# One stationary tile for the high and the low part of a router's gate in a fused Mamba and mixture-of-experts kernel

## The chip, the cores and the metric

The kernel runs on one core of a Trainium2 chip. The metric is the device time of one execution in microseconds. Before the change three runs took 1786.15, 1787.10 and 1788.11 us, a median of 1787.1 us.

## The reference

The input x is 32 sequences of 512 tokens with 256 features, in float32. Each token is layer-normalised, and two branches are added to x:

```python
xn = _layernorm(x, axis=-1)
x = x + _L0_attn_ref(xn, ...) + _L0_ffn_ref(xn, ...)
```

The first branch is a Mamba block: a projection to 2 x 512 features, a causal convolution of four taps, silu, a projection to B, C and dt (64 + 64 + 1 columns), the state recurrence, a gate and a projection back to 256 features. The second branch is a router with eight experts, of which each token uses the best one:

```python
logits = xt @ gate_w + gate_b
sel = jnp.argmax(jax.nn.softmax(logits, axis=-1), axis=-1)
out = expert_w[sel] applied to the token, plus expert_b[sel]
```

Only the argmax of the logits counts, so they have to be exact enough not to swap two experts. (The third line above is shortened; the reference computes all experts and multiplies by a one-hot row.)

## The kernel before, in words

A pair is two sequences, 1024 tokens, eight blocks of 128 (`QB`). There are 16 pairs. The program is written as a software pipeline of `step(n, ...)`: one step does the second half of pair n (scan levels, products, output) and the first half of pair m = n + 1 (turn of xn, input projection, convolution, logits, exponents, routing). Each engine has its own `step` with its work in an order written out by hand, and semaphores between them count instructions. The first, second and last three steps stand outside a loop of two steps per turn (`Fori`); within the loop PE returns to the loop's start five times. After the 16 pairs the tokens lie in DRAM sorted by expert, and 136 tiles of 128 tokens are multiplied with their expert's weights (lines 593 to 610 and 1092 to 1098, 1176).

Exact products are made of float32r parts: a matrix is split into a high and a low part, and the product is high x high, high x low and low x high, summed in PSUM. For the router, xn is turned once per pair into `xt_hi` and `xt_lo` (features in partitions, tokens along the free axis), as halves `k` of 128 features. `gate_hi` and `gate_lo` are stationary tiles of 128 x 128 with eight columns in use and zeros in the others. `logits(m, ab)` (line 431) does six matmuls of 512 columns for sequence `ab`: three products for each of two feature halves. It leaves 8 logits for 512 tokens in partitions 0 to 7 of a PSUM bank.

ScalarE then copies these eight rows to `lgt` and adds the bias `gb` (in `staged`, line 619). Later `turn_logits(m)` (line 445) turns them, with each 128-token block of `lgt` as the stationary tile and the 8 x 8 identity as the moving one, so that a token's eight logits stand beside each other; VectorE takes the maximum, ranks and counts from there (`route_count`).

Around these, PE does in this order (in `step`): the product with the state for the first sequence (`product_y(n, 0, c)`, line 509), the turn of xc for the second sequence (`turn_xc`, line 471), the two `logits`, `product_y(n, 1, 0)` and `(n, 1, 1)`, the token products (`token_products`, line 422), `product_y(n, 1, 2)` and `(n, 1, 3)`, the turn of C (`turn_states`, line 438), `turn_logits`, the turn of B, and the exponents (line 457) with the output products (line 525) between them. The stage banks, two of them, are shared by the turn of xc, logits, token products, turns and exponents: a stage waits until ScalarE has copied the one two before it.

At the start SP issues the load of x, six small loads that count on `small_loaded` (lines 295 to 297), then w_in and the large ones. VectorE clears both gate tiles and fills eight columns of each (lines 1013 to 1020).

Of the kernel before, what the change touches and what calls it, by code (L numbers as in the profile page):

```python
# [7 lines left out]
P = 128  # L8
F32 = mybir.dt.float32
F32R = mybir.dt.float32r  # L10
# [3 lines left out]
ALU = mybir.AluOpType  # L14
ACT = mybir.ActivationFunctionType
# [3 lines left out]
L = 512  # L19
# [4 lines left out]
E = 8  # L24
KB = L // P
QB = 2 * KB
KD = DM // P
# [2 lines left out]
MAPS = LEVELS + 2  # L30
XS_W = DM + 1
NO_TOKEN = 1 << 20

PROJ = 2 * KD + 4 * CD
STAGE_B, STAGE_C = 21, 12
STAGE = STAGE_B + STAGE_C
B_LOGIT, B_BC, B_CT, B_LGT, B_BT, B_EXP, B_RANK = 0, 2, 5, 6, 7, 8, 20
# [82 lines left out]


def mamba_moe(nc, x, w_in, w_x, w_out, conv, a_row, gate_w, gate_b, ew, eb, smap, mask, ident_d, upper_d,
              rows_d, out):
    T = x.shape[0]
    NPAIR = T // (P * QB)
    CAP = T + P
# [9 lines left out]
    with ExitStack() as ctx:  # L136
        def sb(name, shape, dt=F32):
            return ctx.enter_context(nc.sbuf_tensor(name, shape, dt))
# [9 lines left out]
        def banks(name):  # L148
# [9 lines left out]
        xt_hi = sb("xt_hi", [P, KD, 2, L], F32R)  # L158
        xt_lo = sb("xt_lo", [P, KD, 2, L], F32R)
# [18 lines left out]
        xct = sb("xct", [P, KB, DI])  # L178
        gm = sb("gm", [P, 2, KB * L])
        res = sb("res", [P, QB, DM])  # L180
        lgt = sb("lgt", [E, 2, L])
        lg = sb("lg", [P, QB, E])
        eq = sb("eq", [P, QB, E])
        oh = sb("oh", [P, E, QB])
# [11 lines left out]
        wx = sb("wx", [P, CD, 2 * DS + 1])  # L196
        wout_hi = sb("wout_hi", [P, CD, DM], F32R)
        wout_lo = sb("wout_lo", [P, CD, DM], F32R)
        gate_hi = sb("gate_hi", [P, KD, P], F32R)
        gate_lo = sb("gate_lo", [P, KD, P], F32R)  # L200
        smap_r = sb("smap_r", [P, MAPS * P], F32R)
        masks = sb("masks", [P, LEVELS * P // 2], U8)
        ident = sb("ident", [P, P])
        rows = sb("rows", [P, rows_d.shape[1]])
# [1 line left out]
        ones = sb("ones", [P, P], BF16)  # L206
        convs = sb("convs", [P, CD, DC + 2])
        a_neg = sb("a_neg", [P, DS])
        gb = sb("gb", [E, 1])

        proj_bank, stage_bank, yout_bank = (banks(n) for n in ("proj", "stage", "yout"))
        unit_bank = yout_bank + proj_bank
# [12 lines left out]
        g_stage = gm_flat[:, KD * 2 * DI:KD * (2 * DI + E)].rearrange("p (k n) -> p k n", k=KD)  # L225
# [5 lines left out]
        small_loaded, win_loaded, large_loaded, win_split, large_ready, pool_consts = map(  # L231
            sem, ("small_loaded", "win_loaded", "large_loaded", "win_split", "large_ready", "pool_consts"))
# [33 lines left out]
        table_step, table_ready, pads_ready, pads_sent = map(  # L266
            sem, ("table_step", "table_ready", "pads_ready", "pads_sent"))
# [21 lines left out]
        @block.sync  # L289
        def _(sp_eng):  # L290

            sp_eng.dma_start(xn[0][:, :, 0:DM], x_pair[0]).then_inc(x_loaded[0], 16)
            small = [(ident[:, :], ident_d), (rows[:, :], rows_d), (a_neg[:, :], a_row), (gb[:, :], gate_b),
                     (convs[:, :, :], conv.rearrange("(c p) n -> p c n", p=P)),
                     (g_stage, gate_w.rearrange("(k p) n -> p k n", p=P))]
            for dst, src in small:
                sp_eng.dma_start(dst, src).then_inc(small_loaded, 16)
            sp_eng.dma_start(w_stage, w_in.rearrange("(k p) n -> p k n", p=P)).then_inc(win_loaded, 16)
            large = [(wx[:, :, :], w_x.rearrange("(c p) n -> p c n", p=P)),
                     (wo_stage, w_out.rearrange("(c p) n -> p c n", p=P)),  # L300
                     (up_stage, upper_d), (smap_stage, smap), (mask_stage, mask)]
            for dst, src in large:
                sp_eng.dma_start(dst, src).then_inc(large_loaded, 16)
            sp_eng.dma_start(xn[1][:, :, 0:DM], x_pair[1]).then_inc(x_loaded[1], 16)
            sp_eng.dma_start(res[:, :, :], x_pair[0]).then_inc(res_loaded, 16)

            def pair_loads(n):
                nxt = n.plus(2)

                after(sp_eng, xs_sent[n.par], n.visits(16 * QB, 16 * QB))  # L310
                sp_eng.dma_start(xn[n.par][:, :, 0:DM], x_pair[nxt.i * 2 + nxt.off]).then_inc(x_loaded[n.par], 16)

                after(sp_eng, rs_sent[n.par], n.visits(16 * QB, 16 * QB))
                sp_eng.dma_start(res[:, :, :], x_pair[n.i * 2 + n.off + 1]).then_inc(res_loaded, 16)

            with sp_eng.Fori(0, NPAIR // 2 - 1) as i:
                pair_loads(Pair(i, 0))
                pair_loads(Pair(i, 1))
            after(sp_eng, rs_sent[0], 16 * QB * (NPAIR // 2))
            sp_eng.dma_start(res[:, :, :], x_pair[NPAIR - 1]).then_inc(res_loaded, 16)  # L320


            sp_eng.wait_ge(yout_done, YOUT * (NPAIR - 1))
            sp_eng.dma_start(ew_sb.rearrange("p (e k n) -> p e k n", e=E, k=KD),
                             ew.rearrange("e (k p) n -> p e k n", p=P)).then_inc(ew_loaded, 16)
            sp_eng.dma_start(eb_sb, eb).then_inc(ew_loaded, 16)

            for par in range(2):
                sp_eng.wait_ge(xs_sent[par], 16 * QB * (NPAIR // 2))
            sp_eng.wait_ge(pads_sent, 32 * (E + 1))  # L330
            sp_eng.wait_ge(table_ready, 1)

            def load_xs(row, r):
                sp_eng.dma_start(xs_t[r], xs_dram[bass.ds(row, P), :]).then_inc(xs_got[r], 16)

            def load_rs(row, r):
                sp_eng.dma_start(rs_t[r], rs_dram[bass.ds(row, P), :]).then_inc(rs_got[r], 16)

            row = of_tiles(mybir.EngineType.SP, 0, NR - P)
            for r in range(TILE_RING):  # L340
                load_xs(row[r], r)

            for par in range(2):
                sp_eng.wait_ge(rs_sent[par], 16 * QB * (NPAIR // 2))
            for r in range(TILE_RING):
                load_rs(row[r], r)
            with sp_eng.Fori(0, NT // TILE_RING - 1) as i:
                row = of_tiles(mybir.EngineType.SP, i * TILE_RING + TILE_RING, NR - P)
                for r in range(TILE_RING):

                    sp_eng.wait_ge(out_sent[r], i * 16 + 16)
                    load_xs(row[r], r)
                    load_rs(row[r], r)
# [3 lines left out]
        def _(pe):  # L357
# [68 lines left out]
            def logits(m, ab):  # L426
                ps = stage.begin(m, STAGE, B_LOGIT + ab)
                n = 0
                for k in range(KD):
                    for wi, xi in ((gate_hi, xt_hi), (gate_hi, xt_lo), (gate_lo, xt_hi)):  # L430
                        ins = pe.matmul(ps[:, :], wi[:, k, :], xi[:, k, ab, :], start=(n == 0), stop=(n == 3 * KD - 1))
                        n += 1
                ins.then_inc(stage_full, 1)

# [6 lines left out]
            def turn_logits(m):  # L441
                after(pe, stage_copied, m.count(STAGE, B_LOGIT + 2))
                ps = stage.begin(m, STAGE, B_LGT)
                for q in range(QB):
                    ins = pe.matmul(ps[:, q * E:(q + 1) * E], lgt[:, q // KB, q % KB * P:(q % KB + 1) * P],
                                    ident[0:E, 0:E], start=True, stop=True)
                ins.then_inc(stage_full, 1)

            def exponents(m, e):
# [124 lines left out]
                if do_cd:  # L574
                    product_out(n, 3)

            pe.wait_ge(small_loaded, 16 * 6)
            step(Pair(0, -1), True, False)
            step(Pair(0, 0), True, True)
            with pe.Fori(0, NPAIR // 2 - 2) as i:  # L580
# [35 lines left out]
        def _(act):  # L616
            def staged(pair, k, out_ap, in_ap, fn=ACT.Copy, **kw):
                after(act, stage_full, pair.count(STAGE, k + 1))
                act.activation(out_ap, in_ap, fn, **kw).then_inc(stage_copied, 1)  # L619

            def bank(pair, k):
                return stage_bank[(pair.off * STAGE + k) % 2]
# [48 lines left out]
            def step(n, do_ab, do_cd):  # L671
                m = n.plus(1)
# [23 lines left out]
                if do_ab:  # L696
                    w = 2 * DS + 1

                    after(act, bdtc_ready, m.plus(-1).count(1, 1))
                    for ab in range(2):  # L700
                        staged(m, B_LOGIT + ab, lgt[:, ab, :], bank(m, B_LOGIT + ab)[0:E, :], ACT.Identity, bias=gb[:, :])
                if do_cd:
                    gated_high(n, 0, CD - 1)
                if do_ab:
# [25 lines left out]
                if do_ab:  # L730
                    staged(m, B_RANK, rk[:, :], bank(m, B_RANK)[:, 0:2 * E])

            act.wait_ge(small_loaded, 16 * 6)
            act.activation(a_neg[:, :], a_neg[:, :], ACT.Exp).then_inc(a_exp, 1)
            act.wait_ge(win_loaded, 16)
            act.activation(win_hi[:, :, :], w_stage, ACT.Copy).then_inc(win_split, 1)
# [18 lines left out]
        def _(dve):  # L755
# [254 lines left out]

            ln_stats_of(Pair(0, 0))

            dve.memset(gate_hi[:, :, :].bitcast(F32), 0.0)
            dve.memset(gate_lo[:, :, :].bitcast(F32), 0.0).then_inc(table_step, 1)
            dve.wait_ge(small_loaded, 16 * 6)
            dve.wait_ge(table_step, 1)
            dve.tensor_copy(gate_hi[:, :, 0:E], g_stage)
            dve.tensor_copy(base[:, :], base0).then_inc(table_step, 1)
            dve.wait_ge(table_step, 2)
            dve.tensor_tensor(gate_lo[:, :, 0:E], g_stage, gate_hi[:, :, 0:E].bitcast(F32), ALU.subtract)  # L1020
            dve.wait_ge(a_exp, 1)
            dve.tensor_scalar(a_neg[:, :], a_neg[:, :], -1.0, None, ALU.mult).then_inc(table_step, 1)
            dve.wait_ge(table_step, 3)
# [198 lines left out]
```

## Time and profile before

| what | value |
|---|---|
| median of three runs | 1787.1 us |
| profiled execution, span from first to last instruction | 1784.8 us |
| around the span (median less span; no time of its own is given for this execution) | 2.3 us |
| PE busy | 1629.3 us (91%) |
| VectorE busy | 1210.2 us (68%) |
| ScalarE busy | 711.7 us (40%) |
| POOL busy | 483.2 us (27%) |
| mean granted TensorE clock | 0.960 |

The span is from the first to the last instruction of the execution that was profiled. Busy time is the time in which at least one instruction of the engine is recorded as running; matmuls are pipelined, so the distance between the starts of two matmuls says more of their cost than the duration of one. The granted clock is a share of 2.4 GHz: 1.00 is 2.4 GHz and 0.50 is 1.2 GHz, and a value between them is the mean of a stretch with both.

### The profile page before, as it was taken

The page shows a single profiled execution, that of the slowest core. Times are in us where ns is not written, and L with a number is a line of the kernel's source. Part 1 is how long each engine was busy: PE and PEld are TensorE (multiplying, and loading weights), DVE is VectorE, ACT ScalarE, POOL GpSimd, SP SyncE. Part 2 cuts the span into 40 slices and gives each one's busy share as a digit, 9 for nine tenths or more (in the row PEclk, how much of TensorE's full clock was granted, in tenths as well). Part 3 has the DMA queues.
Part 4 walks back from the last instruction along what each step waited for, and adds up shares of the span by engine and source line. Part 5 has one row for each costly group of instructions (what it writes and reads, how often), then busy time and mean ns, then how long its engine had stood idle before and what let it go on. Part 6 is the DMA issues. An engine that isn't in the chain of part 4 may idle for free. (4 is left out here: it accounts for less than half of the span.)

```text
span 1784.8 us, 31537 instructions
## 1 busy us (share of the span) xinstructions
PE 1629.3 (91%) x9744; PEld 1285.5 (72%) x9745; DVE 1210.2 (68%) x2818; ACT 711.7 (40%) x1419; POOL 483.2 (27%) x483
## 2 busy tenths in 40 slices
PE   6799999999999999999999998999999996877776
PEld 5678787778777777778777877787878775666655
DVE  6767677767677676768586867676767665545544
ACT  4444444343544444444444444434343531222221
POOL 1302122121313131303040312112131307355665
PEclk9899999999999999999999999999999996988888
DMA  4000202020202020201111020202020205377775
GB/s 138 24 24 21 75 11 85 8 90 1 95 1 97 1 96 1 97 1 54 43 47 51 32 65 24 73 10 86 3 94 1 72 1 189 111 230 233 221 233 180
DMA packets 97501, 130.18 MB, mean 73 GB/s; under 512 B 12797, under 2 KB 83968, under 8 KB 97217
## 3 DMA queue, kind: packets, MB, share of 16 engines
q1 hardware_dynamic: 77664, 75.43, 14.1%
q0 software_dynamic: 19680, 52.79, 8.2%
q8 instruction: 83, 1.36, 0.3%
q14 instruction: 74, 0.60, 0.1%
HBM read 75.41 MB, written 53.81 MB: 72 GB/s over the span
## 5 line engine op out<-in xcount | busy, mean ns | idle before, releaser
L509 PE MATMUL yout<-gm,xct 128*128 128x512 f32 (+3 forms) x1024 | 285.1, 434 | 0.7 <-issue 0.7
L509 PEld LDWEIGHTS yout<-gm,xct 128*128 128x128 f32 x1024 | 180.9, 191 | 106.1 <-issue 63.2
L1121 POOL DMA_INDIRECT xs_dram<-xn,pos x128 | 126.6, 989 | 336.8 <-DVE pos L930 302.7
L790 DVE SCALAR_TENSOR_TENSOR xc<-proj,convs,xc 128x511 f32<-128x511 f32 (+2 forms) x192 | 143.8, 749 | 93.6 <-ACT xc L637 88.9
L790 DVE SCALAR_TENSOR_TENSOR xc<-yout,convs,xc 128x511 f32<-128x511 f32 (+2 forms) x192 | 143.7, 748 | 79.5 <-ACT xc L637 74.8
L1176 POOL DMA_INDIRECT out_x<-xc,pos x136 | 136.5, 1004 | 96.9 <-DVE pos L1092 57.0
L482 PEld LDWEIGHTS level<-fac 64*128 64x128 f32 x1792 | 114.4, 194 | 65.2 <-issue 65.2
L834 DVE SCALAR_TENSOR_TENSOR xc<-xc,convs,yout 128x512 f32<-128x512 f32 x128 | 95.6, 747 | 91.1 <-PE yout L509 88.4
L482 PE MATMUL level<-fac 64*128 64x64 f32 x1792 | 129.3, 285 | 24.9 <-DVE gm L822 24.9
L525 PE MATMUL yout<-wout_hi,gy_hi 128*128 128x256 f32 x512 | 149.9, 293 | 1.0 <-DVE res L850 0.9
L525 PE MATMUL yout<-wout_hi,gy_lo 128*128 128x256 f32 x512 | 148.1, 289 | 0.0
L525 PE MATMUL yout<-wout_lo,gy_hi 128*128 128x256 f32 x512 | 147.8, 289 | 0.0
L1106 POOL TENSOR_SCALAR var_eps<-mv 128x8 f32<-128x8 f32 x16 | 3.8, 240 | 525.6 <-DVE mv L764 525.6
L1121 POOL DMA_INDIRECT rs_dram<-res,pos x128 | 123.1, 962 | 59.7 <-issue 37.8
L657 ACT ACTIVATE gy_hi<-gz 128x512 fp32r<-128x512 f32 x128 | 78.5, 624 | 137.1 <-DVE gz L837 137.1
L751 ACT ACTIVATE xc<-proj 128x256 f32<-128x256 f32 x136 | 51.8, 383 | 187.4 <-PE proj L594 184.8
L422 PE MATMUL stage<-wx,xc 128*128 128x129 f32 x1024 | 117.1, 274 | 0.4 <-ACT lgt L619 0.4
L422 PEld LDWEIGHTS stage<-wx,xc 128*128 128x128 f32 x1024 | 115.6, 191 | 0.8 <-issue 0.8
L619 ACT ACTIVATE fac<-stage 128x384 f32<-128x384 f32 x192 | 85.8, 487 | 74.4 <-PE stage L457 73.3
L408 PE MATMUL yout<-xt_hi,win_hi 128*128 128x512 f32 x256 | 110.8, 433 | 0.0
L408 PE MATMUL proj<-xt_hi,win_hi 128*128 128x512 f32 x256 | 110.5, 432 | 0.0
L822 DVE COPY_PREDICATED gm<-masks,level 128x512 f32<-128x512 uint8 x112 | 98.3, 878 | 14.0 <-PE level L482 13.8
(176 smaller groups left out, 3575.2 us busy)
## 6 DMA issues: line engine op xcount, KB each, us to landing
xn<-xs_dram SPq DMA_DIRECT2D x136, 128.5 KB, 3.2
xc<-rs_dram SPq DMA_DIRECT2D x136, 128.0 KB, 3.2
xn<-in_x SPq DMA_DIRECT2D x16, 1024.0 KB, 7.8
res<-in_x SPq DMA_DIRECT2D x16, 1024.0 KB, 5.7
out_x<-xc,pos POOLq DMA_INDIRECT x136, 3.3
xs_dram<-xn,pos POOLq DMA_INDIRECT x128
rs_dram<-res,pos POOLq DMA_INDIRECT x128, 2.4
xc<-in_ew SPq DMA_DIRECT2D x1, 2048.0 KB, 18.7
```

What stands on the lines that cost most here:

```text
L408: ins = pe.matmul(ps[:, :], wi[:, k, w], xi[:, k, ab, :], start=(n == 0), stop=(n == 3 * KD - 1))
L422: ins = pe.matmul(ps[:, s * w:(s + 1) * w], blk(xc[m.par], ab, j)[:, c, :], wx[:, c, :], start=(c == 0), stop=(c == CD - 1))
L482: ins = pe.matmul(level_bank[ab][:, j * P:j * P + P // 2], kq, right, start=True, stop=True)
L509: ins = pe.matmul(ps[:, j * P:L], xct[:, j, c * P:(c + 1) * P], gm[:, ab, j * L:(j + 1) * L - j * P], start=(j == 0), stop=(j == KB - 1))
L525: ins = pe.matmul(ps[:, s * DM:(s + 1) * DM], g[:, c, :], w[:, c, :], start=(k == 0), stop=(k == 3 * CD - 1))
L619: act.activation(out_ap, in_ap, fn, **kw).then_inc(stage_copied, 1)
L657: act.activation(gy_hi[n.par][:, c, ab, :], gz[n.par][:, c, ab, :], ACT.Copy).then_inc(y_high, 1)
L790: ins = dve.scalar_tensor_tensor(out_c[:, s:L], unit_bank[u % 4][:, 0:L - s], convs[:, c, DC - 1 - s:DC - s], out_c[:, s:L], ALU.mult, ALU ...
L822: dve.copy_predicated(right, masks[:, l * w:(l + 1) * w].rearrange("p (g h) -> p g h", h=h).unsqueeze(1) .to_broadcast([P, 2 * KB, g, h]), ...
L834: dve.scalar_tensor_tensor(y, y, convs[:, c, DC + 1:DC + 2], yout_bank[u % 2][:, :], ALU.mult, ALU.add).then_inc(yout_done, 1)
L1121: pool.indirect_dma_start(dst, bass.IndirectOffsetOnAxis(ap=pos[pair.par][:, q:q + 1], axis=0), rows_sb[:, q, :], None).then_inc(sent, 16)
L1176: pool.indirect_dma_start(out[:, :], bass.IndirectOffsetOnAxis(ap=tok_i[r], axis=0), rs_t[r], None, bounds_check=T - 1, oob_is_err=False). ...
```

## The change

The two gate tiles become one, `gate_two`: its columns 0 to 7 hold the high part, columns 32 to 39 (`LOW = 32`) the low part, and the rest zeros. `gate_hi` and `gate_lo` are views of it. A logit step then does two matmuls for each feature half: `gate_two` with `xt_hi` and `gate_two` with `xt_lo`. Partitions 0 to 7 of the bank hold high x (high + low), partitions 32 to 39 low x (high + low), which includes the product low x low that was not made before. ScalarE copies partitions 0 to 39 with a bias that is zero beyond row 7. In the turn, the moving operand is `both`, two 8 x 8 identities in rows 0 to 7 and 32 to 39 with zeros between, so that the matmul adds the two groups of rows. `both` comes by one more small load, which all waits on `small_loaded` count; one memset goes.

```diff
+LOW = 32
-        lgt = sb("lgt", [E, 2, L])
+        lgt = sb("lgt", [LOW + E, 2, L])
-        gate_hi = sb("gate_hi", [P, KD, P], F32R)
-        gate_lo = sb("gate_lo", [P, KD, P], F32R)
+        gate_two = sb("gate_two", [P, KD, P], F32R)
+        gate_hi = gate_two[:, :, 0:E]
+        gate_lo = gate_two[:, :, LOW:LOW + E]
-        gb = sb("gb", [E, 1])
+        gb = sb("gb", [LOW + E, 1])
+        both = sb("both", [LOW + E, E])
...
-            small = [(ident[:, :], ident_d), (rows[:, :], rows_d), (a_neg[:, :], a_row), (gb[:, :], gate_b),
+            small = [(ident[:, :], ident_d), (rows[:, :], rows_d), (a_neg[:, :], a_row), (gb[:, :], gate_b), (both[:, :], both_d),
...
-                    for wi, xi in ((gate_hi, xt_hi), (gate_hi, xt_lo), (gate_lo, xt_hi)):
-                        ins = pe.matmul(ps[:, :], wi[:, k, :], xi[:, k, ab, :], start=(n == 0), stop=(n == 3 * KD - 1))
+                    for xi in (xt_hi, xt_lo):
+                        ins = pe.matmul(ps[:, :], gate_two[:, k, :], xi[:, k, ab, :], start=(n == 0), stop=(n == 2 * KD - 1))
...
                     ins = pe.matmul(ps[:, q * E:(q + 1) * E], lgt[:, q // KB, q % KB * P:(q % KB + 1) * P],
-                                    ident[0:E, 0:E], start=True, stop=True)
+                                    both[:, :], start=True, stop=True)
...
-            pe.wait_ge(small_loaded, 16 * 6)
+            pe.wait_ge(small_loaded, 16 * 7)
...
-                        staged(m, B_LOGIT + ab, lgt[:, ab, :], bank(m, B_LOGIT + ab)[0:E, :], ACT.Identity, bias=gb[:, :])
+                        staged(m, B_LOGIT + ab, lgt[:, ab, :], bank(m, B_LOGIT + ab)[0:LOW + E, :], ACT.Identity, bias=gb[:, :])
...
-            dve.memset(gate_hi[:, :, :].bitcast(F32), 0.0)
-            dve.memset(gate_lo[:, :, :].bitcast(F32), 0.0).then_inc(table_step, 1)
+            dve.memset(gate_two[:, :, :].bitcast(F32), 0.0).then_inc(table_step, 1)
...
-        "gate_b": np.asarray(L0_ffn_gate_b)[:, None],
+        "gate_b": np.concatenate([np.asarray(L0_ffn_gate_b), np.zeros(LOW, np.float32)])[:, None].astype(np.float32),
+        "both_d": np.concatenate([np.eye(E), np.zeros((LOW - E, E)), np.eye(E)]).astype(np.float32),
```

## Rows read from the trace of the kernel before

**Rows 1.** The page, busy us (share of the span) and instructions.

```profile
PE 1629.3 (91%) x9744; PEld 1285.5 (72%) x9745; DVE 1210.2 (68%) x2818; ACT 711.7 (40%) x1419; POOL 483.2 (27%) x483
```

**Rows 2.** Busy time by stretch, cut at each pair's turn; columns as headed.

```profile
core 0: us, PE busy (x) PEld busy (x) DVE busy (x) ACT busy (x) POOL busy (x), PEclk, DMA share, GB/s
...
146.02:238.96 92.94, 89.95 (x560) 71.20 (x559) 67.32 (x148) 40.99 (x80) 20.24 (x21) 0.98 0.14 46
238.96:330.77 91.81, 88.64 (x560) 69.71 (x559) 67.27 (x148) 40.87 (x80) 20.23 (x21) 1.00 0.14 47
330.77:424.72 93.95, 88.92 (x559) 69.79 (x558) 67.27 (x148) 40.86 (x80) 20.29 (x21) 1.00 0.14 47
424.72:518.29 93.57, 90.98 (x559) 71.96 (x559) 67.58 (x148) 40.97 (x80) 20.29 (x21) 0.96 0.14 46
...
893.58:988.50 94.92, 90.23 (x559) 71.20 (x558) 67.37 (x148) 40.99 (x80) 20.30 (x21) 0.98 0.14 46
988.50:1081.89 93.39, 90.97 (x560) 72.00 (x559) 67.59 (x148) 40.97 (x80) 20.24 (x21) 0.96 0.14 46
...
1269.28:1361.02 91.74, 88.61 (x559) 69.68 (x559) 67.07 (x148) 40.87 (x80) 20.23 (x21) 1.00 0.14 47
1361.02:1453.95 92.93, 89.89 (x559) 71.12 (x558) 64.09 (x132) 40.98 (x80) 18.32 (x19) 0.98 0.10 35
```

**Rows 3.** Timeline of PE, 686 to 701 us: start, us, instruction, idle before it.

```profile
686.84 0.50 PE L431 MATMUL stage<-xt_hi,gate_hi 128*128 128x512 f32 x1 [0.20 <-ACT xct L619]
687.18 0.39 PE L431 MATMUL stage<-xt_lo,gate_hi 128*128 128x512 f32 x1
...
689.71 4.47 PE L509 MATMUL yout<-gm,xct 128*128 128x512 f32 x16
694.02 7.31 PE L422 MATMUL stage<-wx,xc 128*128 128x129 f32 x64
```

**Rows 4.** Timeline of ScalarE (ACT), 686 to 690 us.

```profile
686.19 1.09 ACT L619 ACTIVATE xct<-stage 128x512 f32<-128x512 f32 x2 [0.26 <-PE stage L471]
688.53 0.68 ACT L619 ACTIVATE lgt<-stage,gb 8x512 f32<-8x512 f32 x1 [1.25 <-PE stage L431]
689.91 0.68 ACT L619 ACTIVATE lgt<-stage,gb 8x512 f32<-8x512 f32 x1 [0.70 <-PE stage L431]
```

**Rows 5.** Timeline of VectorE (DVE), 689 to 693 us.

```profile
689.27 0.65 DVE L764 BATCH_NORM_AGGREGATE mv<-stats 128x2 f32<-128x6 f32 x8 [0.16 <-DVE stats L759]
692.06 0.75 DVE L834 SCALAR_TENSOR_TENSOR xc<-xc,convs,yout 128x512 f32<-128x512 f32 x1 [2.15 <-PE yout L509]
```

**Rows 6.** Timeline of all engines, 705 to 709 us.

```profile
705.94 1.55 POOL L1113 TENSOR_TENSOR bdt<-bc,sp 128x512 f32<-128x512 f32 x1 [13.83 <-DVE sp L880]
...
706.01 1.95 PE L445 MATMUL stage<-ident,lgt 8*128 8x8 f32 x16
...
707.89 0.66 PE L438 MATMUL stage<-ident,bdt 128*128 128x128 f32 x4
```

**Rows 7.** Groups by line and shape, weight loads: busy us, mean ns, idle before.

```profile
L422 PEld LDWEIGHTS stage<-wx,xc 128*128 128x128 f32 x1024 | 115.6, 191 | 0.8 <-issue 0.8
L482 PEld LDWEIGHTS level<-fac 64*128 64x128 f32 x1792 | 114.4, 194 | 65.2 <-issue 65.2
...
L445 PEld LDWEIGHTS stage<-ident,lgt 8*128 8x128 f32 x256 | 29.7, 186 | 2.7 <-issue 2.7
```

**Rows 8.** Timeline of all engines, 0 to 17 us.

```profile
2.77 0.38 SPq L297 DMA_DIRECT2D gb<-in_gate_b  x1
...
4.17 0.47 SPq L298 DMA_DIRECT2D gm<-in_w_in  x1
...
10.14 1.91 ACT L736 ACTIVATE win_hi<-gm 128x2048 fp32r<-128x2048 f32 x1 [2.08 <-DMA gm<-in_w_in]
...
14.92 2.28 DVE L1026 TENSOR_TENSOR win_lo<-gm,win_hi 128x2048 fp32r<-128x2048 f32 x1
```

**Rows 9.** Busy time by stretch behind the turn at 424.72.

```profile
424.70:428.00 3.30, 3.22 (x24) 2.63 (x23) 3.20 (x5) 1.43 (x4) 2.13 (x2) 1.00 0.00 0
428.00:431.50 3.50, 2.75 (x8) 1.95 (x9) 3.36 (x8) 2.03 (x5) 0.65 (x1) 0.53 0.00 0
```

More of the change, by code:

```diff
@@ L122, in mamba_moe @@
 def mamba_moe(nc, x, w_in, w_x, w_out, conv, a_row, gate_w, gate_b, ew, eb, smap, mask, ident_d, upper_d,
-              rows_d, out):
+              both_d, rows_d, out):
     T = x.shape[0]
@@ L731, in step @@
                     staged(m, B_RANK, rk[:, :], bank(m, B_RANK)[:, 0:2 * E])
-            act.wait_ge(small_loaded, 16 * 6)
+            act.wait_ge(small_loaded, 16 * 7)
             act.activation(a_neg[:, :], a_neg[:, :], ACT.Exp).then_inc(a_exp, 1)
@@ L1011, in _ @@
             ln_stats_of(Pair(0, 0))
-            dve.memset(gate_hi[:, :, :].bitcast(F32), 0.0)
-            dve.memset(gate_lo[:, :, :].bitcast(F32), 0.0).then_inc(table_step, 1)
-            dve.wait_ge(small_loaded, 16 * 6)
+            dve.memset(gate_two[:, :, :].bitcast(F32), 0.0).then_inc(table_step, 1)
+            dve.wait_ge(small_loaded, 16 * 7)
             dve.wait_ge(table_step, 1)
-            dve.tensor_copy(gate_hi[:, :, 0:E], g_stage)
+            dve.tensor_copy(gate_hi, g_stage)
             dve.tensor_copy(base[:, :], base0).then_inc(table_step, 1)
             dve.wait_ge(table_step, 2)
-            dve.tensor_tensor(gate_lo[:, :, 0:E], g_stage, gate_hi[:, :, 0:E].bitcast(F32), ALU.subtract)
+            dve.tensor_tensor(gate_lo, g_stage, gate_hi.bitcast(F32), ALU.subtract)
             dve.wait_ge(a_exp, 1)
```

## The prediction

> **What bounds the kernel now.** I read the page's busy times first. TensorE (PE) is busy for 1629.3 of 1784.8 us, VectorE for 1210.2 and ScalarE for 711.7 [rows 1]. That is a mean over two stages, so I cut the span at the starts of the turn of the logits, one cut for each of the 16 pairs. A pair takes 91.7 to 94.9 us, and PE is busy for all but 2.4 to 5.0 us of it, while VectorE has some 25 us free and the DMAs are at 0.14 [rows 2]. So PE's own work sets the pace of the 16 pairs, which end near 1540 us; the expert tiles behind them run nothing that is edited. Next I looked at the timeline of PE around the two logit steps, and at ScalarE, VectorE and POOL beside it, for what would be late if PE came sooner. Last I looked at the granted clock, because pairs of the same instructions differ by 2 us.
>
> **What is removed.** In the pair at 686.84 the first logit matmul starts at 686.84, the second at 687.18, and the next stage's first matmul at 689.71 [rows 3]. The twelve matmuls (two steps, two halves of the features, three products) therefore take 2.87 us, and one in the flow takes (689.71 - 687.18) / 11 = 0.230 us from start to start. The 0.39 to 0.50 us that a row gives for one is its latency, which overlaps with the next one's, and is not what goes. The change keeps eight of the twelve: 4 x 0.230 = 0.92 us for each pair. All 16 pairs have the stage, so 16 x 0.92 = 14.7 us of PE time go, on the engine that sets the pace.
>
> For the price of one such matmul the Trainium skill ("TensorE: Matmul & The Clock Gate", in the part on what happens when a matmul is issued) states N / 2.4 + 2.5 ns between warm matmuls, which is 216 ns at 512 columns, called an estimate here. By it the term would be 64 x 0.216 = 13.8 us, 0.9 us less than by the rows [rows 3]. The rows decide.
>
> **What could keep the 0.92 us from arriving.** I went through each wait after the logits.
> - The first logit matmul waits 0.20 us for ScalarE's copy of the turned xc [rows 3]; it starts as before. The second step needs the last of these copies, done at 686.19 + 1.09 = 687.28 [rows 4]; it would start at 687.18 + 3 x 0.230 = 687.87, still behind it by 0.6 us. The product behind the logits needs the same copy and starts at 688.79.
> - ScalarE copies the logits at 688.53 and 689.91, after waits of 1.25 and 0.70 us for PE [rows 4]. They come 0.46 and 0.92 us earlier: the first ends at 688.75, the second starts at 688.99. They copy 40 partitions instead of 8, with 512 elements in each; the 128-partition copies of 512 elements at 686.19 take 0.55 us apiece in the flow (1.09 for two), so partitions cost nothing there. The token products, which wait for these copies, start at 694.02 - 0.92 = 693.10, 3.4 us after them.
> - VectorE ends its statistics at 689.27 + 0.65 = 689.92 and then waits 2.15 us for the first product, until 692.06 [rows 5]. With the product 0.92 us earlier it still waits 1.2 us, so nothing there is late.
> - From there on token products, softplus, VectorE's long run and the exponents are all released by one another, and by PE first: POOL's product for the turned B ends at 705.94 + 1.55 = 707.49, 0.40 us before PE takes it at 707.89 [rows 6]. All of it shifts together. The next pair's loads and the scatters follow the same chain and have tens of us of room at a DMA share of 0.14 [rows 2].
>
> **The turn.** It keeps its 8 matmuls (16 records), 1.95 us long [rows 6], but contracts over 40 partitions instead of 8, against the two-diagonal tile in place of the identity. The trace has no 40-row weight load, so I bound it by its neighbours: 186 ns for 8 rows, 191 ns for 128 rows, 194 ns for 64 rows [rows 7]. In the flow a record takes (707.89 - 706.01) / 16 = 0.1175 us now [rows 6], and a 128-row one of the token products 7.31 / 64 = 0.114 us [rows 3]. So a turn changes by between 16 x -0.0035 = -0.06 us and, if each record takes on the 8 ns that the slowest of the neighbouring loads has more, 16 x 0.008 = +0.13 us; over 16 pairs -0.9 to +2.0 us. I take 0, as the 128-row loads and the 8-row ones are 5 ns apart.
>
> **The start.** One more small DMA is issued, between the bias and the convolution rows. Such an issue takes 0.38 to 0.47 us on SP, so w_in goes out 0.4 us later than at 4.17 [rows 8]. ScalarE's split of w_in then starts at about 10.57 instead of 10.14 and ends at 12.5; VectorE takes its result only at 14.92, because it is busy with the first layer norm until then [rows 8]. The cover is 14.92 - 12.05 = 2.9 us now, 2.4 after; without it the start would be 0.4 us later. One memset goes as well, on VectorE ahead of a wait for POOL, which hides it. Start: 0, at worst +0.4 us.
>
> **The clock.** The lengths of the pairs fall in groups. Among pairs that read 1.00 for the granted clock, those with no return of the loop in them take 91.8 us (238.96 and 1269.28), those with one 93.9 to 94.1 (330.77 and three more) [rows 2]. The loop's return costs 2.2 us and stays. Pairs that read 0.96 take 93.4 to 93.7 (five of them, as 424.72 and 988.50), and pairs at 0.98 take 92.9 (146.02, 1361.02), or 94.92 with a return in them (893.58) [rows 2]. So a stretch at 1.2 GHz costs 1.6 to 1.9 us where it is long (0.96) and 1.0 to 1.2 where it is short (0.98). The eight that there are sum to 12.1 us. They start in one place: behind the turn. In the pair at 424.72 the clock reads 1.00 from 424.7 to 428.0, and 0.53 in the 3.5 us after that [rows 9]. In the 424.7 to 428.0 stretch PE turns logits (1.95 us of 8-column matmuls) and B. All pairs have that turn, but only eight of fifteen have the low, so when the turn falls on the chip's own time must decide as well, and the change shifts that for every pair and shortens the pair by 0.92 us. The lows come at least as easily as before, because the turn is the same and the pair around it has less dense work. Bounds: no pair low, -12.1 us; all fifteen low at 1.79, 26.9 - 12.1 = +14.8 us. I take half of the seven pairs that are free now as becoming low: 3.5 x 1.79 = +6.3 us. It is a choice between the ends; I lean up because the free pairs are the only ones that can change to low, and the low ones had every chance to be free in the same order of work.
>
> The Trainium skill ("TensorE: Matmul & The Clock Gate", Part 1) states that the low clock is the default and that matmul activity lifts it. That the clock falls behind the thinnest stage agrees [rows 9]. By that rule taking dense matmuls out speaks against the change.
>
> **Sum.** -14.7 (matmuls), 0 (turn), 0 (start), +6.3 (clock) = -8.4 us. Against the profiled span of 1784.8 that is 1776.4; the median of the runs is 2.3 us longer than the span, so I forecast 1787.1 - 8.4 = 1778.7 us.
>
> **Rivals.**
> - *The lows stay as they are.* Their number does not change, and the whole 14.7 us arrive: 1772.4 us. For it: the three runs before lie within 2 us of each other, as if the number of lows did not vary much. Against it: the pairs' length, on which the pattern must hang, changes. 0.25.
> - *Fewer lows.* The turn has five times the rows in the array, or the new timing misses the spots: 4 to 8 lows fewer, 1787.1 - 14.7 - 6 to 12 = 1760 to 1766. Nothing in the rows shows that rows count. 0.07.
> - *The lows eat the gain.* All fifteen pairs go low at full length: 1787.1 - 14.7 + 14.8 = 1787.2. For it: the long lows cost about what the return of the loop costs, so pairs of both kinds would be of near-equal length and fall alike. 0.12.
> - *Slower: the turn doubles.* If the array took a stationary tile of 40 rows in two passes where it takes 8 rows in one, each record would take 2 x 0.1175 = 0.235 us, the turn 3.9 us, and the kernel 16 x 1.95 = 31.2 us more: 1787.1 - 14.7 + 31.2 = 1803.6. It decides from a turn over 1.95 + 0.92 = 2.87 us. Against it: 64-row loads take 194 ns and 128-row ones 191 [rows 7]. 0.03.
> - That it doesn't do what it says (a third product left in, or no PE time saved because ScalarE's copies hold the second step) is excluded by the 0.6 us worked out above, but for one more wait that I have missed; 0.03, near 1787.
>
> **How the numbers follow.** The forecast has the remaining 0.50, with a range of its own of 1774.5 to 1783.5 (one to six more lows). The range for 8 in 10 takes in the unchanged lows below and most of the way to the eaten gain above: 1770 to 1785. Below 1783.5 I call it faster; 0.2% or 3.6 us is about what a measurement of this kernel tells from no change. Faster: 0.50 + 0.25 + 0.07 and 0.03 of the eaten gain (fourteen rather than fifteen lows, some of them short) = 0.85. Same: 0.12. Slower: 0.03.
>
> **What would show it.** In the changed kernel's timeline of PE, four matmuls for each logit step, 1.95 us from the first logit matmul to the product behind it, at a mean of 0.230 in the flow. The wait for the copy before the second step absent. The turn at 1.9 to 2.05 us. Pairs that read 1.00 at 90.9 us, and 93.0 with the loop's return. Then the count of pairs under 1.00: eight would be the first rival, eleven or twelve the forecast, fifteen the third. The forecast is wrong if pairs at 1.00 don't shorten by 0.9, and its clock term is wrong if the count stays or falls.

## The result, and the profile after

Seven runs of the changed kernel lie between 1776.03 and 1783.05 us with a median of 1781.09; seven of the kernel before have a median of 1787.1. The ratio is 0.9955, with a 95% interval of 0.9939 to 0.9972: faster by 0.28% to 0.61%. The two medians lie 6.0 us apart, and the ratio is worth 8.0 us of 1787.1. A later set of six runs gives 0.9957 (0.9941 to 0.9973).

| | before | after |
|---|---|---|
| median | 1787.1 us | 1781.1 us |
| profiled execution, span | 1784.8 us | 1781.0 us |
| mean granted TensorE clock | 0.960 | 0.948 |
| PE records | 9744 | 9680 |
| PE busy | 1629.3 us | 1632.8 us |

The page of the changed kernel, its first part:

```profile
PE 1632.8 (92%) x9680; PEld 1289.7 (72%) x9681; DVE 1211.3 (68%) x2817; ACT 711.3 (40%) x1419; POOL 482.0 (27%) x483
```

Against [rows 1], 64 matmuls are gone and PE is nonetheless busy for 3.5 us longer in this execution. In a second profiled execution of each kernel (below) it is busy for 6.7 us less, 1625.2 against 1631.9. So the instructions left, and what the clock then took back differs from execution to execution. The logits themselves, in the timeline of PE (start us, us, instruction, idle before it):

```profile
681.80 0.50 PE L434 MATMUL stage<-xt_hi,gate_two 128*128 128x512 f32 x1 [0.20 <-ACT xct L622]
682.14 0.39 PE L434 MATMUL stage<-xt_lo,gate_two 128*128 128x512 f32 x1
...
683.75 4.48 PE L512 MATMUL yout<-gm,xct 128*128 128x512 f32 x16
...
700.06 1.95 PE L448 MATMUL stage<-both,lgt 40*128 40x8 f32 x16
```

From the first logit matmul to the product behind them it is 683.75 - 681.80 = 1.95 us, where [rows 3] had 2.87: the 0.92 us are gone, in the flow at (683.75 - 682.14) / 7 = 0.230 us each. The turn of 40 rows takes the 1.95 us that the turn of 8 rows took [rows 6]. ScalarE and VectorE are not in the way either:

```profile
683.03 0.68 ACT L622 ACTIVATE lgt<-stage,gb 40x512 f32<-40x512 f32 x1 [0.80 <-PE stage L434]
683.95 0.68 ACT L622 ACTIVATE lgt<-stage,gb 40x512 f32<-40x512 f32 x1 [0.23 <-PE stage L434]
```

```profile
686.11 0.75 DVE L837 SCALAR_TENSOR_TENSOR xc<-xc,convs,yout 128x512 f32<-128x512 f32 x1 [1.23 <-PE yout L512]
```

(The first two rows are the timeline of ScalarE, the third that of VectorE.) Both still wait for PE, only less long: 0.80 and 0.23 us where [rows 4] had 1.25 and 0.70, and 1.23 where [rows 5] had 2.15. The groups by shape give the turn's 40-row loads 188 ns and its matmuls 254:

```profile
L448 PE MATMUL stage<-both,lgt 40*128 40x8 f32 x256 | 31.2, 254 | 0.0
L448 PEld LDWEIGHTS stage<-both,lgt 40*128 40x128 f32 x256 | 29.7, 188 | 2.7 <-issue 2.7
```

Then the pairs, as busy time by stretch, cut at each pair's turn (the columns of [rows 2]; PEclk is the third number from the right):

```profile
144.80:235.63 90.83, 87.61 (x555) 68.94 (x555) 67.04 (x148) 40.88 (x80) 20.26 (x21) 1.00 0.14 47
235.63:327.70 92.07, 89.08 (x555) 70.41 (x554) 67.58 (x148) 40.99 (x80) 20.24 (x21) 0.98 0.14 47
327.70:421.86 94.16, 90.30 (x555) 71.29 (x554) 67.44 (x148) 41.00 (x80) 20.21 (x21) 0.96 0.14 47
421.86:514.76 92.90, 90.17 (x555) 71.31 (x554) 67.60 (x148) 41.00 (x80) 20.32 (x21) 0.96 0.14 46
...
609.18:700.06 90.88, 87.61 (x556) 68.86 (x555) 67.26 (x148) 40.86 (x80) 20.22 (x21) 1.00 0.14 47
...
981.33:1072.26 90.93, 87.77 (x555) 69.03 (x554) 67.31 (x148) 40.88 (x80) 20.29 (x21) 1.00 0.14 47
```

The three pairs above that read 1.00 are the only ones of fourteen, and they take 90.8 to 90.9 us, 0.92 under the 91.8 of [rows 2]. The other eleven read 0.96 or 0.98: each has a low in it, which is a stretch at 1.2 GHz. Before, on the same fourteen, eight did. The new lows start where the old ones did, behind the turn ([rows 9] show the like of it before; here the turn starts at 794.04):

```profile
793.90:797.20 3.30, 3.23 (x24) 2.57 (x22) 3.19 (x4) 1.41 (x3) 2.08 (x2) 1.00 0.00 0
797.20:800.70 3.50, 2.70 (x9) 1.88 (x9) 3.36 (x8) 1.95 (x6) 0.75 (x1) 0.60 0.00 0
```

**Where the 14.7 us went, in the two profiled executions.** Cut at the first logit matmul of each pair, the fourteen full pairs take 1307.9 us before (126.85 to 1434.78) and 1299.0 after (126.54 to 1425.57). That is 8.9 us less, where 14 x 0.92 = 12.9 went in matmuls; so 4.0 us were given back there by lows. What lies ahead of these pairs is 0.3 us shorter. What lies behind the last pair's first logit is 5.4 us longer, although no instruction of that part changed but one pair's logits. In sum -8.9 - 0.3 + 5.4 = -3.8 us, which is 1784.8 to 1781.0. The experiments ask two things of this: what makes the lows, and whether the change made the last part longer.

### The profile page after: what moved, and what is told of

Read it like the earlier page. It is cut to its first block and busy times, and to the rows that moved or that the text cites. A ratio compares the mean times of both kernels' runs of the same rounds, so it can differ in the third digit from the quotient of the medians.

```text
span 1781.0 us, 31409 instructions
## 1 busy us (share of the span) xinstructions
PE 1632.8 (92%) x9680; PEld 1289.7 (72%) x9681; DVE 1211.3 (68%) x2817; ACT 711.3 (40%) x1419; POOL 482.0 (27%) x483
## 3 DMA queue, kind: packets, MB, share of 16 engines
q1 hardware_dynamic: 77748, 75.44, 13.9%
## 5 line engine op out<-in xcount | busy, mean ns | idle before, releaser
L793 DVE SCALAR_TENSOR_TENSOR xc<-proj,convs,xc 128x511 f32<-128x511 f32 (+2 forms) x192 | 143.8, 749 | 95.4 <-ACT xc L640 90.8
L825 DVE COPY_PREDICATED gm<-masks,level 128x512 f32<-128x512 uint8 x112 | 98.3, 877 | 14.0 <-PE level L485 13.9
```

The lines of the kernel that those rows point to most:

```text
L793: ins = dve.scalar_tensor_tensor(out_c[:, s:L], unit_bank[u % 4][:, 0:L - s], convs[:, c, DC - 1 - s:DC - s], out_c[:, s:L], ALU.mult, ALU ...
L825: dve.copy_predicated(right, masks[:, l * w:(l + 1) * w].rearrange("p (g h) -> p g h", h=h).unsqueeze(1) .to_broadcast([P, 2 * KB, g, h]), ...
```

## The experiments

In this section a pair is low if its granted clock is under 1.00 between its first logit matmul and the next one's. Counts are of the fourteen full pairs of the one profiled execution of each kernel; medians and ratios are over all its runs. The granted clock is on record for every run, and it bears the counts out: 0.954 to 0.963 for the kernel before, 0.945 to 0.954 for the changed kernel and those with two, four or eight matmuls out, 0.962 to 0.970 with the turn moved between two products, and 0.968 to 0.972 with it split.

| kernel | median us | ratio to before (95%) | fourteen pairs, us | low pairs |
|---|---|---|---|---|
| before, first and second profile | 1787.1, 1788.0 | | 1307.9, 1308.2 | 8, 8 |
| 40-row turn alone | 1788.0 | 0.9994 (0.9984 to 1.0003) | 1308.6 | 8 |
| two of twelve matmuls out | 1787.9 | 0.9997 (0.9985 to 1.0009) | 1308.4 | 13 |
| four out, 8-row turn | 1782.5 | 0.9967 (0.9953 to 0.9982) | 1301.4 | 12 |
| after, first and second profile | 1781.1, 1780.1 | 0.9955, 0.9957 | 1299.0, 1300.6 | 11, 11 |
| eight out | 1771.5 | 0.9896 (0.9881 to 0.9911) | 1289.4 | 11 |
| after, turn between two products | 1766.5 | 0.9875 (0.9861 to 0.9889) | 1290.9 | 7 |
| before, turn between two products | 1779.8 | 0.9953 (0.9939 to 0.9966) | 1300.5 | 3 |
| after, turn split | 1763.4 | 0.9855 (0.9839 to 0.9870) | 1284.9 | 2 |
| before, turn split | 1778.6 | 0.9939 (0.9925 to 0.9953) | 1298.2 | 1 |
| after, turn ahead of the token products | 1819.7 | 1.0178 (1.0165 to 1.0192) | 1331.4 | 12 |

**One part of the change alone: the turn over 40 rows.** The kernel before, with the stacked identities, the 40-row copy and bias, the extra load, and three products.

```diff
-                                    ident[0:E, 0:E], start=True, stop=True)
+                                    both[:, :], start=True, stop=True)
```

> The kernel before with one part of the change: the turn contracts over 40 rows against the two stacked identities (the extra rows are zeros), the logits keep their three products. Theory 1 (the turn costs the same, and the lows of the clock hang on when the turn falls, not on its rows): the turn stays at 1.95 us per pair, a pair at full clock stays at 91.8 us (93.9 with the loop's return), seven to nine of the fifteen pairs have a low, and the median is that of the kernel before within 2 us. Theory 2 (five times the rows in the array count as more work and lift the clock, or 40 rows cost a second pass): fewer than five pairs with a low and 1775 to 1782 us, or a turn of over 2.2 us and over 1791 us.

Measured: the ratio 0.9994 takes in 1; the turn's weight loads have a median of 188 ns and its matmuls 253, and a full-clock pair takes 91.85 us:

```profile
616.43:708.28 91.85, 88.68 (x559) 69.78 (x559) 67.24 (x148) 40.89 (x80) 20.25 (x21) 1.00 0.14 47
427.19:520.49 93.30, 90.91 (x560) 71.89 (x559) 67.60 (x148) 41.00 (x80) 20.30 (x21) 0.96 0.14 46
```

So the 40 rows cost nothing that can be told, and there are eight low pairs as before. The rival of the slower turn falls, and so does the one of rows that lift the clock. The bigger copy and the extra load at the start are in this kernel too and cost nothing that can be seen.

**The other part alone: four matmuls out.** The low gate part is left out of the logits, the turn stays on 8 rows.

```diff
-                    for wi, xi in ((gate_hi, xt_hi), (gate_hi, xt_lo), (gate_lo, xt_hi)):
+                    for wi, xi in ((gate_hi, xt_hi), (gate_hi, xt_lo)):
```

> The kernel before with the product low gate x high xn left out, so two logit matmuls for each feature half and the turn still on 8 rows (the logits lack their low part). Theory 1: the same as the changed kernel: a pair at full clock takes 90.9 us, 11 to 13 of 15 pairs have a low, median 1776 to 1783 us. Theory 2 (the 40-row turn or the extra load at the start costs some of the gain): a median under 1775 us, with 7 to 9 lows.

Measured: 1782.5 us, 12 low pairs, and 90.94 us for a pair at full clock. That is the changed kernel's result within the intervals: the effect is in the count of matmuls, and the other parts neither add nor take anything that can be told.

**How the gain goes with what is taken out.** The same edit for one sequence only (two matmuls of twelve), and with one product left for each feature half (eight of twelve). Both leave parts of the product out of the logits.

```diff
+                    for wi, xi in ((gate_hi, xt_hi), (gate_hi, xt_lo), (gate_lo, xt_hi))[:3 if ab else 2]:
...
+                    for wi, xi in ((gate_hi, xt_hi),):
```

> The kernel before with the low gate x high xn product left out for the first sequence only, so two of twelve matmuls go instead of four. Pairs at full clock take 91.3 us (93.5 with the return): 16 x 0.46 = 7.4 us of matmuls. Theory 1 (how many pairs have a low depends on the pair's length against the chip's own time): more lows than before, nine to twelve of fifteen, and a median of 1782 to 1787 us, so the first half of the cut brings little. Theory 2 (the clock term grows with what is taken out in proportion): 1784 to 1785 us, half of the change's 6 us, with ten lows. Theory 3 (lows do not change): 1780 us.

> The kernel before with both low products left out, so one product for each feature half and sequence: eight of twelve matmuls go. Pairs at full clock take 89.9 us (92.1 with the return): 16 x 1.84 = 29.4 us of matmuls. Theory 1 (the lows depend on the pair's length against the chip's own time and saturate): seven to eleven lows, no more than in the changed kernel, and a median of 1754 to 1764 us, so that the second four matmuls bring 17 to 27 us where the first four brought 6. Theory 2 (less dense work makes more lows, in proportion): fifteen lows and 1768 to 1776 us.

Two matmuls out brought nothing that can be told from zero: 1787.9 us, and at most 2.7 us by the interval, against 7.4 us of matmuls. The pair at full clock did get shorter, by 0.43 us, but there is one such pair left of fourteen. Busy time by stretch of that kernel:

```profile
426.60:517.98 91.38, 88.25 (x557) 69.47 (x557) 67.20 (x148) 40.88 (x80) 20.23 (x21) 1.00 0.14 47
612.98:705.93 92.95, 90.43 (x557) 71.75 (x556) 67.58 (x148) 40.98 (x80) 20.28 (x21) 0.96 0.14 46
```

Eight out brought some 17 us of 29.4, with eleven low pairs and 89.98 us at full clock:

```profile
607.75:697.73 89.98, 86.89 (x551) 68.23 (x551) 67.21 (x148) 40.75 (x80) 20.23 (x21) 1.00 0.14 48
697.73:791.82 94.09, 89.64 (x552) 70.69 (x551) 67.68 (x148) 40.87 (x80) 20.35 (x21) 0.96 0.14 47
```

The counts run 8, 13, 11 to 12, 11 for zero, two, four and eight matmuls out. So less dense work does not make more lows in proportion. For two matmuls theory 1 had the count about right (nine to twelve were written, 13 came) and its time too low, 1782 to 1787 us. For eight, its count took in the eleven, and its time of 1754 to 1764 was too low. Two things were missed there: nine of the eleven lows are long ones (6.8 us at 1.2 GHz), where five of eight were before, and the first pair took 84.9 us where it had taken 83.7. Theory 2's time of 1768 to 1776 came in, its fifteen lows did not.

**Where the turn falls in time.** The traces show what decides on a pair. In each of them the granted clock changes only at the points of one regular grid in time, to within 0.01 us. For the eight executions with the turn in its old place (before, after, each of them again, the 40-row turn, and two, four and eight matmuls out) I took the place of the turn's first matmul within its step of the grid, as a share of the step, for the fourteen pairs of each. Of these 112 turns, 59 start from 0.784 of a step, over the next point, to 0.258, and each has a low of 6.8 us behind it. Another 21 start from 0.273 to 0.384, and each has one of 3.4 us. The other 32 start from 0.391 to 0.780, and none has a low behind it. (Two low pairs in the table, one each with the 40-row turn and with two matmuls out, have theirs elsewhere, 36 us behind the turn.) The three groups do not overlap, and their limits are the same with 12, 10, 8 and 4 logit matmuls in a pair. So taking dense matmuls out does not make a low come more easily. It moves the turns, and how many of them fall into the first two groups is the count. Those two take up some 0.6 of a step, so turns spread evenly over it would give eight or nine of fourteen (an estimate from these limits). Why the shorter pairs put 11 to 13 there and the full ones eight was not worked out.

**The turn of the logits between dense work.** In the changed kernel, the turn moves from between the turns of C and B to between the third and fourth product of the second sequence; the stage numbers and ScalarE's copy move with it.

```diff
-B_LOGIT, B_BC, B_CT, B_LGT, B_BT, B_EXP, B_RANK = 0, 2, 5, 6, 7, 8, 20
+B_LOGIT, B_BC, B_CT, B_LGT, B_BT, B_EXP, B_RANK = 0, 2, 6, 5, 7, 8, 20
...
-                    product_y(n, 1, 2), product_y(n, 1, 3)
+                    product_y(n, 1, 2)
+                if do_ab:
+                    turn_logits(m)
+                if do_cd:
+                    product_y(n, 1, 3)
```

> The changed kernel, with the turn of the logits moved from between the turns of C and B to between the third and the fourth product of the second sequence, so that it stands between dense matmuls. Theory 1 (the lows come from the turn of the logits, C and B standing in a row before the waits of the exponents): the lows behind the turn mostly go, at most three of fifteen pairs keep one, pairs take 90.9 us (93.0 with the return), and the median falls by 12 to 18 us to 1763 to 1769 us. Theory 2 (the lows come from the waits of the exponents for ScalarE, which this edit leaves where they are): the count stays at ten or more and the median within 4 us of the changed kernel's 1781.

Measured: 1766.5 us, 14.6 under the changed kernel, with no added or removed work. Seven pairs are low, all short (3.4 us at 1.2 GHz, 0.98 for the pair), and six of these lows start later, 8.2 to 8.6 us behind the start of the moved turn, among the exponents. One of them as busy time by stretch, the whole pair first:

```profile
604.42:696.50 92.08, 89.06 (x556) 70.52 (x555) 67.58 (x147) 40.89 (x81) 20.27 (x20) 0.98 0.14 47
604.42:612.89 8.47, 7.21 (x41) 5.32 (x41) 7.91 (x21) 4.19 (x9) 2.83 (x2) 1.00 0.00 0
612.89:616.30 3.41, 3.41 (x17) 3.41 (x16) 3.21 (x9) 0.93 (x3) 0.00 (x0) 0.50 0.00 0
```

Theory 1 had the time right and three low pairs at most wrong: the turn standing among the other thin stages was the main cause, not the only one. The profiled execution is the slowest of the four runs (1771.9 us, clock 0.962 against 0.966 to 0.969), so seven may be more than is usual.

The same move on the kernel before:

> The kernel before (three products, turn on 8 rows) with the turn of the logits moved to between the third and the fourth product of the second sequence, as in the changed kernel with the same move, whose median was 1766.5 us (ratio to before 0.9875). Theory 1 (the change takes 14.7 us of matmuls, and the rest of what was measured is lows): with the lows behind the turn gone in both, the change between the two moved kernels brings its 14.7 us nearly whole, so this one lies at 1779 to 1783 us, a ratio of 0.995 to 0.998. Theory 2 (the four matmuls are worth less than 0.92 us per pair, as something else holds PE): this one lies within 8 us of the moved changed kernel, under 1775 us.

Measured: 1779.8 us, as theory 1 had it. Between the two moved kernels the ratio is 0.9875 / 0.9953 = 0.9922, or 13.9 us of 1787: over all runs the change is worth nearly its 14.7 us once few lows are left to answer it. In the two profiled executions it is less, 1300.5 - 1290.9 = 9.6 us over fourteen pairs, with three low pairs against seven.

**The turn further forward**, between the first and second product, ahead of the token products.

> The changed kernel, with the turn of the logits moved further forward, between the first and the second product of the second sequence. Theory 1: as for the move to the third product: at most three of fifteen pairs with a low, 1763 to 1769 us, unless the turn makes a low of its own between two dense stretches of 2.2 us each (then lows start about 5 us after its new place). Theory 2 (waits of the exponents): ten or more lows about 20 us behind the turn's new place, and 1777 to 1785 us.

Neither theory had this: 1819.7 us, 1.8% slower than before. The waits of PE (us in total, times, longest) name the reason:

```profile
PE stage L441 <- POOL bdt L1119: 26.7, 16, 4.9
```

and its timeline shows the place:

```profile
720.98 0.60 PE L441 MATMUL stage<-ident,bc 128*128 128x128 f32 x4
723.04 0.66 PE L441 MATMUL stage<-ident,bdt 128*128 128x128 f32 x4 [1.46 <-POOL bdt L1119]
724.13 0.44 PE L460 MATMUL stage<-smap_r,dta_hi 128*128 128x384 f32 x1 [0.43 <-DVE dta_lo L895]
```

Behind the token products PE has to bridge the softplus on VectorE and POOL's product for B. Two products, the turn of C and the turn of the logits did that, with 0.40 us to spare [rows 6]. Without the turn's 1.95 us PE waits 1.46 us for POOL and 0.43 for VectorE in this pair. Over the kernel the waits for POOL's product are 26.7 us where the changed kernel has 3.1 (in its first pair alone), and those for VectorE 6.2 us where it has none: 29.8 of the 38.6 us between the two medians. The low pairs are twelve, against eleven, so they are not the main part. The turn was cover; moved behind the token products it stays so, moved ahead of them it does not.

**The turn split.** C's turn and half of the logits' turn between the third and fourth product, the other half behind the fourth, so that no thin stretch is long and all of it stays behind the token products.

```diff
+                    product_y(n, 1, 2)
+                if do_ab:
+                    after(pe, stage_copied, m.count(STAGE, B_BC + 3))
+                    turn_states(m, B_CT, bc[:, 1, :, :])
+                    turn_logits(m, range(0, QB // 2))
+                if do_cd:
+                    product_y(n, 1, 3)
+                if do_ab:
+                    turn_logits(m, range(QB // 2, QB))
```

> The changed kernel with the turn of C and the first half of the turn of the logits between the third and the fourth product of the second sequence, and the second half behind the fourth, ahead of the turn of B. Theory 1 (a low comes when much thin work stands in a row): no more lows than with the whole turn moved (seven of fifteen pairs, all short), median 1760 to 1768 us. Theory 2 (what counts is the thin work close to the exponents' waits): the half turn and the turn of B in front of the exponents make more or longer lows than the moved turn does, 1768 to 1778 us.

Measured: 1763.4 us, the fastest here, 1.45% under the kernel before and 17.7 us under the changed kernel, with two low pairs of fourteen. Neither of the two lows is behind the thin stages; both start 26 us behind the start of the turn, in pairs with the loop's return. A pair at full clock and one of these two:

```profile
601.54:692.41 90.87, 87.48 (x555) 69.04 (x554) 67.21 (x147) 40.65 (x82) 20.24 (x20) 1.00 0.14 47
692.41:786.42 94.01, 89.11 (x555) 70.45 (x555) 67.26 (x147) 40.97 (x82) 20.29 (x20) 0.98 0.14 47
```

The kernel before with the same split:

> The kernel before (three products, turn on 8 rows) with the turn of the logits split around the fourth product as in the version that measured 1763.4 us. Theory 1 (the change is worth its 14.7 us of matmuls wherever the turn makes no lows): 1776 to 1780 us, 14 to 16 us over the changed kernel with the same split; at most three of fourteen pairs with a low. Theory 2 (part of the gain of the split came from the change itself, as its 40-row turn): less than 10 us between the two, under 1773 us, or more than 19, over 1783 us.

Measured: 1778.6 us with one low pair. Here few lows are left to blur the comparison: fourteen pairs take 1298.2 us without the change and 1284.9 with it, 13.3 us less, where 14 x 0.92 = 12.9 were worked out. The ratio between the two is 0.9855 / 0.9939 = 0.9915, 15.1 us over the whole kernel.

**Both kernels once more**, for what differs from one execution to the next.

> The changed kernel once more, unedited, for a second profiled execution and a wider set of times. Theory 1 (which pairs have a low differs from execution to execution, their number hardly): ten to thirteen of fourteen pairs with a low, other ones than in the first profile in part; the median again 1778 to 1783 us; the part behind the last pair's logits, 355.4 us in the first profile, anywhere from 350 to 356 us, as its own lows fall. Theory 2 (the change itself makes the last part longer by 5 us): 355 us or more there.

> The kernel before once more, unedited, for a second profiled execution. Theory 1: seven to nine of fourteen pairs with a low, in every second pair again for most of the way; the part behind the last pair's logits 350 to 356 us, where the first profile had 350.0. Theory 2 (the part behind the last logits is shorter in this kernel by nature): 350.5 us or less there.

The changed kernel again has eleven low pairs, in part other ones; the kernel before again eight. The part behind the last pair's first logit, as busy time of that one stretch in three executions: the kernel after, the first time,

```profile
1425.57:1781.00 355.43, 279.52 (x1386) 223.24 (x1386) 179.10 (x567) 76.78 (x193) 178.44 (x180) 0.85 0.56 175
```

after, the second time,

```profile
1427.41:1777.60 350.19, 271.39 (x1386) 216.69 (x1386) 178.71 (x567) 77.29 (x193) 179.31 (x180) 0.87 0.58 178
```

and the kernel before with the 40-row turn.

```profile
1435.83:1792.00 356.17, 278.13 (x1390) 222.73 (x1390) 179.06 (x567) 76.92 (x193) 178.37 (x180) 0.86 0.57 175
```

It is 350.0 and 353.4 us in the two of the kernel before. So the changed kernel itself gave 355.4 and 350.2 us, and the kernel with all twelve logit matmuls and the 40-row turn gave 356.2: theory 2 falls, and the 5.4 us in the first comparison are chance, not the change. The longest three (355.4 to 356.2, the third with four matmuls out) have clocks of 0.85 to 0.86, and the shortest (349.7 to 350.2) have 0.87 to 0.88, but the clock is not all of it: with eight matmuls out this part took 352.4 us at 0.86. What else differs there was not looked into. The runs of one kernel spread by 5 to 7 us, and the slowest of them have the lowest granted clock: for the changed kernel again, 1785.7 us at 0.946 and the other five at 1779.5 to 1781.1 with 0.951 to 0.954.

## Why the prediction came out

It said 1778.7 us in 1770 to 1785; 1781.1 was measured. The move of -8.4 us lies inside the ratio's interval, which is -5.0 to -10.9 us of 1787.1; between the medians it is -6.0. That the sum came so near is in part luck: the clock's term was a choice half way between two ends, and the two misses below, one too much for the clock and one saving that did not arrive, partly set each other off: 4.0 to 5.6 us instead of 6.3 for the one, 13.8 instead of 14.7 for the other.

- *The matmuls* (-14.7 us): right for each full pair. 0.92 us per pair by the timeline, 90.8 to 90.9 us for a pair at full clock, 13.3 us over fourteen pairs where the lows are out of the way. But only fifteen of the sixteen pairs can give it, as the next point shows, and that makes 13.8 us.
- *Nothing behind the logits is late*: right for the full pairs, by the waits of ScalarE and VectorE above. It missed one place, the first pair, which has no product between logits and token products. There PE now waits 1.32 us for the copy of the logits instead of 0.40, which is 0.92 us more and as much as that pair saves (timeline of PE, before and after):

```profile
46.42 2.81 PE L422 MATMUL stage<-wx,xc 128*128 128x129 f32 x23 [0.40 <-ACT lgt L619]
...
46.75 1.47 PE L425 MATMUL stage<-wx,xc 128*128 128x129 f32 x11 [1.32 <-ACT lgt L622]
```

- *The turn* (0): right, 1.95 us.
- *The start* (0): no cost that can be told. The first logit matmul is at 43.4 and 43.0 us after and at 43.1 and 43.4 before.
- *The clock* (+6.3 us): the direction was right, and over the fourteen pairs the size was too large: +4.0 us in the first profile and +5.6 in the second (1307.9 - 1300.6 = 7.3 of 12.9 arrived). Two things were off. The count of free pairs was six and not seven: the stretch from 54.99, which I counted among the fifteen, is the start-up pair, at 0.94. And all lows were priced at 1.79 us, while a low in a pair with the loop's return costs less: 94.16, 94.42 and 94.39 us at 0.96, against the 93.0 that such a pair would take at full clock (93.96 - 0.92; the split kernel has 92.9), are 1.1 to 1.4 us, and 93.99 and 94.07 at 0.98 are 1.0. A reason that I gave has fallen as well: that less dense work makes lows come more easily. The limits within which a turn is hit are the same with eight matmuls out as with none.

What the runs show of the clock's part is that the lows start behind the turn of the logits, that moving or splitting the turn takes most or all of these away, and that the place of the turn on the grid of the clock's changes decides in all 112 pairs which of them is hit. The prediction's other reason, that the chip's own time decides and the change shifts the turns against it, is borne out. The number that it gave for this, half of the free pairs, was a choice and not worked out from the turns' places, and the change could have shifted them the other way as well.

The Trainium skill ("TensorE: Matmul & The Clock Gate", Part 1) states that activity lifts the clock from its low default. The runs agree in kind: in the low of [rows 9] the clock is at 0.50 until 435.0 us and back at 1.00 from there, among the output products of line 525, and the same instructions with the thin ones apart keep it at 1.00 in twelve of fourteen pairs.

The Trainium skill ("TensorE: Matmul & The Clock Gate", Part 2) states 216 ns from one warm 512-column matmul to the next; by it the term would be an estimate of 13.8 us. The runs have 230 ns here: seven matmuls in 683.75 - 682.14 = 1.61 us, and 4 x 0.230 = 0.92 us is what a pair at full clock lost.

## What to carry to other kernels

On an engine that sets the pace, price what is removed by the distance between starts, and then look at what the granted clock does: here the clock took back a third or more of a certain gain, and for two matmuls all of it. Look for the longest run of thin matmuls and put dense ones between; without adding or removing work that brought 18 us in the changed kernel, more than the 15 us of matmuls that were saved, and some 11 us (0.9939) in the kernel before. Before moving a thin stage, ask which latency of another engine it covers, for moved past that point it costs more than it ever took.

## What the hardware showed that I had not expected

- Being recorded as busy did not keep the clock up. Ahead of the fall in [rows 9] PE was busy for 3.22 of 3.30 us, with no wait of over 0.1 us, and so it was ahead of all five long lows of the kernel before; ahead of the three short ones it had one wait of 1.06 to 1.15 us. What stood there were the turn's 8-column matmuls with a weight load each, the turn of B and the first exponents.
- The granted clock changed only at the points of a regular grid in time that does not follow the program's pairs: turns that start in the same part of its step have the same low behind them, or none, in 112 of 112 pairs.
- A contraction over 40 partitions costs what one over 8 does: 188 against 186 ns a load, 254 against 252 a matmul.
- The same program differs by 7 us from run to run with its instructions the same, its slower runs at the lower granted clock; the last part alone took 350.2 and 355.4 us in two executions.
